# Weights of three phases loaded into their own buffers during the phase ahead

## What was changed

The weights of `si`, `so` and `rw` get buffers and one semaphore each that live outside the phases. Their loads are issued by SyncE in the phase ahead: those of `si` in `ff` behind the first data load, those of `so` in `sc` behind the copy of the selection table, those of `rw` in `so` behind the first residual load. The waits of the engines for the weights stay where they were.

```diff
+class Ahead:
+    def __init__(self, nc, keep, tag):
+        self.nc, self.keep, self.tag = nc, keep, tag
+        self.loaded = nc.alloc_semaphore(f"{tag}_weights_loaded")
+        self.loads = []
+    def sb(self, name, shape, *copies):
+        t = self.keep.enter_context(self.nc.sbuf_tensor(f"{self.tag}_{name}", shape, F32))
+        self.loads += [(dst(t), src) for dst, src in copies]
+        return t
+    def load(self, sp):
+        for dst, src in self.loads:
+            sp.dma_start(dst, src, allow_slow_non_contiguous=True).then_inc(self.loaded, 16)
...
 # fp4_phase, SyncE
             sp.dma_start(xin[:], x1_v[:, 0:2]).then_inc(s_x, 16)
+            ahead.load(sp)
             sp.wait_ge(s_xtaken, 1)
...
+def ssm_input_weights(nc, keep, sh, in_w, conv_w, conv_b, xp_w, dtp_w, dtp_b):
+    R, DI, KI = 2 * sh.S + 1, sh.DI, sh.KI
+    ahead = Ahead(nc, keep, "si")
+    whole = lambda t: t[:]
+    in_raw = ahead.sb("in_raw", [P, KI, sh.D], (whole, in_w[0:DI, :].rearrange("(m p) d -> p m d", p=P)))
...
+    dtb = ahead.sb("dtb", [P, DI], (whole, bcast_row(dtp_b, DI)))
+    return ahead, in_raw, xp_raw, cw, cb, dtw, dtb
...
 # ssm_input_phase
-        s_w = sem("weights_loaded")
+        s_w = ahead.loaded
+        ph.sems.append(s_w)
...
-            sp.dma_start(in_raw[:], in_w[0:DI, :].rearrange("(m p) d -> p m d", p=P)).then_inc(s_w, 16)
-            sp.dma_start(xp_raw[0:R - 1, :], xp_w[1:R, :]).then_inc(s_w, 16)
-            sp.dma_start(xp_raw[R - 1:R, :], xp_w[0:1, :]).then_inc(s_w, 16)
-            sp.dma_start(cw[:], conv_w.rearrange("(m p) a j -> p m (a j)", p=P)).then_inc(s_w, 16)
-            sp.dma_start(cb[:], conv_b.rearrange("(m p) -> p m", p=P), allow_slow_non_contiguous=True).then_inc(s_w, 16)
-            sp.dma_start(dtw[:], bcast_row(dtp_w.rearrange("d a -> (d a)"), DI)).then_inc(s_w, 16)
-            sp.dma_start(dtb[:], bcast_row(dtp_b, DI)).then_inc(s_w, 16)
-
             def channels(b):
...
 # ssm_scan_phase, SyncE
             sp.dma_start(sel[Q1:Q1 + KR, :], sel[0:KR, :]).then_inc(s_sel2, 16)
+            ahead.load(sp)
             schedule(sp, turn)
...
 # ssm_output_phase, SyncE
-            sp.dma_start(wz_raw[:], in_w[DI:2 * DI, :].rearrange("(m p) d -> p m d", p=P)).then_inc(s_w, 16)
-            sp.dma_start(wo_raw[:], out_w.rearrange("(o p) d -> p o d", p=P)).then_inc(s_w, 16)
-            for dst, src in ((g_bc, ln_g), (b_bc, ln_b), (d_bc, d_skip)):
-                sp.dma_start(dst[:], bcast_row(src, DI)).then_inc(s_w, 16)
-
...
             load_residual(0, 0)
+            next_ahead.load(sp)
             step(2, 0)
...
 # rwkv_phase, SyncE
-            for n, w in enumerate((w_r, w_k, w_v)):
-                sp.dma_start(w_raw[:, n], w.rearrange("(o p) i -> p o i", p=P)).then_inc(s_w, 16)
-            for n, m in enumerate((mu_r, mu_k)):
-                sp.dma_start(mu[:, n], m.rearrange("(k p) -> p k", p=P),
-                             allow_slow_non_contiguous=True).then_inc(s_w, 16)
             for w in range(2):
                 sp.dma_start(xin[:, w], x_v[w, :, 0]).then_inc(s_x[w], 16)
...
 # build
+        si_w = ssm_input_weights(nc, keep, sh, l1("in_proj_w"), l1("conv_w"), l1("conv_b"), l1("x_proj_w"),
+                                 l1("dt_proj_w"), l1("dt_proj_b"))
+        fp4_phase(nc, sh, ident, x1, f0("w_gate"), f0("w_up"), f0("w_down"), x2, si_w[0])
+        ssm_input_phase(nc, sh, ident, x2, si_w, u_tok, dt_parts, du_parts, bc)
+        so_w = ssm_output_weights(nc, keep, sh, l1("in_proj_w"), l1("ln_g"), l1("ln_b"), l1("D"), l1("out_proj_w"))
+        ssm_scan_phase(nc, sh, l1("A_log"), dt_parts, du_parts, bc, y, so_w[0])
+        rw_w = rwkv_weights(nc, keep, sh, f1("W_r"), f1("W_k"), f1("W_v"), f1("mu_r"), f1("mu_k"))
+        ssm_output_phase(nc, sh, ident, x2, y, u_tok, so_w, x3, rw_w[0])
+        rwkv_phase(nc, sh, ident, x3, rw_w, out)
```

More of the change, by code:

```diff
@@ L1018, in rescale, with fp4_phase @@
         return engine.tensor_tensor(self.blocks(dst), self.blocks(self.xn[:]), self.wide(self.scale), ALU.mult)
-def fp4_phase(nc, sh, ident, x1, w_gate, w_up, w_down, x2):
+def fp4_phase(nc, sh, ident, x1, w_gate, w_up, w_down, x2, ahead):
     identf, _ = ident
@@ L1415, with ssm_input_phase @@
 DT_MIN, DT_MAX = 1e-4, 10.0
-def ssm_input_phase(nc, sh, ident, x2, in_w, conv_w, conv_b, xp_w, dtp_w, dtp_b, u_tok, dt_parts, du_parts, bc):
+def ssm_input_weights(nc, keep, sh, in_w, conv_w, conv_b, xp_w, dtp_w, dtp_b):
[3 more added lines that the diff above has]
+    in_raw = ahead.sb("in_raw", [P, KI, sh.D], (whole, in_w[0:DI, :].rearrange("(m p) d -> p m d", p=P)))
+    xp_raw = ahead.sb("xp_raw", [R, DI], (lambda t: t[0:R - 1, :], xp_w[1:R, :]), (lambda t: t[R - 1:R, :], xp_w[0:1, :]))
+    cw = ahead.sb("cw", [P, KI, sh.CONV], (whole, conv_w.rearrange("(m p) a j -> p m (a j)", p=P)))
+    cb = ahead.sb("cb", [P, KI], (whole, conv_b.rearrange("(m p) -> p m", p=P)))
+    dtw = ahead.sb("dtw", [P, DI], (whole, bcast_row(dtp_w.rearrange("d a -> (d a)"), DI)))
+    dtb = ahead.sb("dtb", [P, DI], (whole, bcast_row(dtp_b, DI)))
+    return ahead, in_raw, xp_raw, cw, cb, dtw, dtb
+def ssm_input_phase(nc, sh, ident, x2, weights, u_tok, dt_parts, du_parts, bc):
     identf, _ = ident
@@ L1434, in ssm_input_phase @@
         sb, psum, sem = ph.sb, ph.psum, ph.sem
-        in_raw = sb("in_raw", [P, KI, D])
-        xp_raw = sb("xp_raw", [R, DI])
+        ahead, in_raw, xp_raw, cw, cb, dtw, dtb = weights
         inT = sb("inT", [P, KD, DI])
         xpT = sb("xpT", [P, KI, R])
[L1439 to L1442, removed]
         xb = sb("xb", [P, TB, D])
@@ L1815, with ssm_scan_phase @@
 DECAY_MIN = 2.0611536224385578e-09
-def ssm_scan_phase(nc, sh, A_log, dt_parts, du_parts, bc, y):
+def ssm_scan_phase(nc, sh, A_log, dt_parts, du_parts, bc, y, ahead):
     B, T, DI, S = sh.B, sh.T, sh.DI, sh.S
@@ L2118, in _, with ssm_output_weights, ssm_output_phase @@
                 turn(it, it % 2, it == 0, it == NI - 1)
-def ssm_output_phase(nc, sh, ident, x2, y, u_tok, in_w, ln_g, ln_b, d_skip, out_w, x3):
+def ssm_output_weights(nc, keep, sh, in_w, ln_g, ln_b, d_skip, out_w):
+    D, DI, KD, KI = sh.D, sh.DI, sh.KD, sh.KI
+    ahead = Ahead(nc, keep, "so")
+    whole = lambda t: t[:]
+    wz_raw = ahead.sb("wz_raw", [P, KI, D], (whole, in_w[DI:2 * DI, :].rearrange("(m p) d -> p m d", p=P)))
+    wo_raw = ahead.sb("wo_raw", [P, KD, DI], (whole, out_w.rearrange("(o p) d -> p o d", p=P)))
+    g_bc = ahead.sb("g_bc", [P, DI], (whole, bcast_row(ln_g, DI)))
+    b_bc = ahead.sb("b_bc", [P, DI], (whole, bcast_row(ln_b, DI)))
+    d_bc = ahead.sb("d_bc", [P, DI], (whole, bcast_row(d_skip, DI)))
+    return ahead, wz_raw, wo_raw, g_bc, b_bc, d_bc
+def ssm_output_phase(nc, sh, ident, x2, y, u_tok, weights, x3, next_ahead):
     identf, _ = ident
@@ L2130, in ssm_output_phase @@
         sb, psum, sem = ph.sb, ph.psum, ph.sem
-        wz_raw = sb("wz_raw", [P, KI, D])
-        wo_raw = sb("wo_raw", [P, KD, DI])
+        ahead, wz_raw, wo_raw, g_bc, b_bc, d_bc = weights
         wzT = sb("wzT", [P, KD, DI])
         woT = sb("woT", [P, KI, D])
-        g_bc = sb("g_bc", [P, DI])
-        b_bc = sb("b_bc", [P, DI])
-        d_bc = sb("d_bc", [P, DI])
         eps_col = sb("eps_col", [P, 1])
@@ L2487, in _, with rwkv_weights, rwkv_phase @@
             schedule(dve, first, step, last_steps)
-def rwkv_phase(nc, sh, ident, x3, w_r, w_k, w_v, mu_r, mu_k, out):
+def rwkv_weights(nc, keep, sh, w_r, w_k, w_v, mu_r, mu_k):
+    KD, D = sh.KD, sh.D
+    ahead = Ahead(nc, keep, "rw")
+    w_raw = ahead.sb("w_raw", [P, 3, KD, D], *[(lambda t, n=n: t[:, n], w.rearrange("(o p) i -> p o i", p=P))
+                                               for n, w in enumerate((w_r, w_k, w_v))])
+    mu = ahead.sb("mu", [P, 2, KD], *[(lambda t, n=n: t[:, n], m.rearrange("(k p) -> p k", p=P))
+                                      for n, m in enumerate((mu_r, mu_k))])
+    return ahead, w_raw, mu
+def rwkv_phase(nc, sh, ident, x3, weights, out):
     identf, _ = ident
@@ L2502, in rwkv_phase @@
         sb, psum, sem = ph.sb, ph.psum, ph.sem
-        w_raw = sb("w_raw", [P, 3, KD, D])
+        ahead, w_raw, mu = weights
         wT = sb("wT", [P, 3, KD, D])
-        mu = sb("mu", [P, 2, KD])
         om = sb("om", [P, 2, KD])
```

## What the kernel has to compute

```python
x = layernorm(x + hyperbolic_attention(x))           # 16 heads
x = layernorm(x + fp4_mlp(x, w_gate, w_up, w_down))
# state-space block, 512 channels, 16 states
xz = x @ in_proj_w.T; x_in, z = xz[..., :512], xz[..., 512:]
u = silu(conv1d(x_in, conv_w, 4 taps) + conv_b)
x_dbl = u @ x_proj_w.T                               # dt_raw, B, C
dt = clip(softplus(x_dbl[..., :1] @ dt_proj_w.T + dt_proj_b), 1e-4, 10)
y = selective_scan(u, dt, A, B, C)                   # 1024 steps, one after the other
y = (layernorm(y) * ln_g + ln_b + D * u) * silu(z)
x = layernorm(x + y @ out_proj_w.T)
# RWKV channel mix
xr, xk = mu_r * x + (1 - mu_r) * x_prev, mu_k * x + (1 - mu_k) * x_prev
x = layernorm(x + sigmoid(xr @ W_r.T) * (relu(xk @ W_k.T) ** 2 @ W_v.T))
```

## Where the time went without the edit

| | |
|---|---|
| median of 3 runs | 5931.76 us (5931.02 to 5932.26) |
| profiled execution's own time | 5937.43 us |
| its span | 5935.7 us |
| mean granted TensorE clock | 0.801 of full speed |
| busy TensorE / VectorE / ScalarE / GpSimd | 82% / 82% / 63% / 18% |
| TensorE weight loads | 35%, overlapped with its matmuls |
| queue of SyncE's transfers (q1) | 181190 packets, 252.90 MB, 13.7% of 16 engines' span |
| queue of ScalarE's transfers (q10) | 17408 packets, 16.78 MB, 0.8% |

### One profiled run, no edit

One profiled execution on the slowest core, in us unless ns is written; L12 is line 12 of the kernel. 1 busy time (PEld: TensorE's weight loads), 2 busy tenths in 40 slices (PEclk: granted clock), 3 DMA queues, 4 the chain that ended last, 5 costly groups with the idle time before them and its releaser, 6 DMA issues. The chain is left out here.

```text
span 5935.7 us, 94538 instructions
## 1 busy us (share of the span) xinstructions
PE 4865.7 (82%) x27420; PEld 2067.8 (35%) x27420; DVE 4843.8 (82%) x10599; ACT 3737.3 (63%) x5393; POOL 1094.7 (18%) x1593
## 2 busy tenths in 40 slices
PE   6979798998979797968999644438888888878877
PEld 3333433343333334325666322201111111115555
DVE  6767776868677677757888588879999999988878
ACT  5656656665656565643444477768888888875533
POOL 0001010100000000101111000014444444435511
PEclk7989999998989898979999866655555555559989
DMA  0000000000000000001111233331111111125522
GB/s 26 1 8 9 8 8 8 8 1 16 1 15 1 16 1 8 1 26 36 41 41 41 68 127 126 122 114 50 50 50 50 50 50 50 50 68 173 173 81 71
DMA packets 198912, 273.62 MB, mean 46 GB/s; under 512 B 13990, under 2 KB 157990, under 8 KB 192455
## 3 DMA queue, kind: packets, MB, share of 16 engines
q1 hardware_dynamic: 181190, 252.90, 13.7%
q10 hardware_dynamic: 17408, 16.78, 0.8%
HBM read 151.14 MB, written 118.49 MB: 45 GB/s over the span
## 5 line engine op out<-in xcount | busy, mean ns | idle before, releaser
L693 DVE TENSOR_REDUCE at_nmax<-at_ps_t 128x1 f32<-128x512 f32 x2048 | 1339.9, 686 | 360.3 <-PE at_ps_t L356 345.0
L518 ACT ACTIVATE at_probsT<-at_ps_s 128x1024 f32<-128x1024 f32 x1024 | 992.4, 1021 | 612.5 <-PE at_ps_s L388 612.5
L356 PE MATMUL at_ps_t<-at_qkT 108*128 108x512 bf16 x2048 | 829.3, 406 | 30.7 <-DVE at_nmax L693 18.3
L2103 DVE SCALAR_TENSOR_TENSOR sc_decayed<-sc_da,sc_state 128x256 f32<-128x256 f32 x2048 | 791.2, 440 | 7.9 <-ACT sc_da L2058 7.9
L2113 DVE CUSTOM_DVE_ANT_0 sc_state<-sc_xd,sc_decayed 128x256 f32<-128x256 f32 x2048 | 775.7, 428 | 1.5 <-DVE sc_decayed L2103 1.5
L2065 ACT ACTIVATE sc_xd<-sc_ps_du,sc_bt 128x512 f32<-128x512 f32 x1024 | 650.9, 693 | 176.9 <-PE sc_ps_du L2006 176.6
L1971 POOL TENSOR_SCALAR sc_xd<-sc_xd 128x1024 f32<-128x1024 f32 x512 | 533.1, 1041 | 803.9 <-ACT sc_xd L2065 803.9
L1995 PE MATMUL sc_da<-sc_parts,sc_sel 24*128 24x512 bf16 x1024 | 566.1, 609 | 119.8 <-DMA sc_sel<-sc_sel 83.5
L2006 PE MATMUL sc_ps_du<-sc_parts,sc_sel 24*128 24x512 bf16 x1024 | 565.1, 609 | 112.8 <-ACT sc_xd L2065 112.8
L378 PE MATMUL at_ps_s<-at_qkT 108*128 108x512 bf16 x2048 | 619.9, 385 | 17.3 <-ACT at_probsT L518 13.6
L2058 ACT ACTIVATE sc_da<-sc_da,sc_a_col 128x1024 f32<-128x1024 f32 x512 | 563.7, 1101 | 0.4 <-PE sc_da L1995 0.4
(11 more groups left out here) (311 smaller groups left out, 7609.9 us busy)
## 6 DMA issues: line engine op xcount, KB each, us to landing
dt_parts<-si_pt SPq DMA_DIRECT2D x64, 384.0 KB, 2.6
du_parts<-si_pu SPq DMA_DIRECT2D x64, 384.0 KB, 3.2
sc_parts<-dt_parts SPq DMA_DIRECT2D x128, 192.0 KB
sc_parts<-du_parts SPq DMA_DIRECT2D x128, 192.0 KB
u_tok<-si_ut SPq DMA_DIRECT2D x8, 2048.0 KB, 8.4
y<-sc_yo SPq DMA_DIRECT2D x256, 64.0 KB
so_yin<-y SPq DMA_DIRECT2D x32, 512.0 KB
so_uin<-u_tok SPq DMA_DIRECT2D x32, 512.0 KB
```

Of the source, the lines that this page charges most:

```text
L356: nc.tensor.matmul(ps_t[c][:], qkT[0:KP, hd, t * P:(t + 1) * P], qkT[0:KP, H + hd, c * HALF:(c + 1) * HALF], start=True, stop=True).then_i ...
L518: nc.scalar.activation(probsT[:, c % RING, :], ps_s[c % 2][:], ACT.Exp).then_inc(s_exp, 1)
L693: nc.vector.tensor_reduce(nmax[:, par, c, t:t + 1], ps_t[c][:], AX_X, ALU.max, negate=True).then_inc(s_max, 1)
L2103: nc.vector.scalar_tensor_tensor(decayed[:, ch], da[q % 2][:, j % 2, ch], DECAY_MIN, state[:, (j - 1) % SRING, ch], ALU.max, ALU.mult).the ...
```

## Measured

Change in run time: -0.28%.

| | before | after |
|---|---|---|
| median of 14 runs | 5931.83 us (5927.85 to 5940.05) | 5916.24 us (5910.2 to 5923.4) |
| ratio, 95% interval | | 0.9972 [0.9964, 0.9980] |
| profiled execution's own time | 5937.43 us | 5920.81 us |
| its span | 5935.7 us | 5919.1 us |
| mean granted TensorE clock | 0.801 | 0.802 |

The change makes the kernel 0.28% faster, 15.6 us by the medians. Since the phases are kept apart by barriers, the trace can be cut at their first instructions and every phase gets its own length. First the kernel before, then the kernel after, by the view of windows, for attention, `ff`, `si`, `sc`, `so` and `rw`. The columns are: stretch, its length in us, busy time and number of instructions of TensorE matmuls, weight loads, VectorE, ScalarE and GpSimd, then the granted clock, the share of the DMA engines and GB/s.

What follows compares the result with a forecast made beforehand. The prediction took three phase starts, where every engine waits for weights, as what the change acts on. Gains of 5.5, 8 and 5.5 us sum to 19, less 0.5 gives 18.5 us, so 5913 us; range 5906 to 5922 us.

Steps and rivals of the forecast that it cites:

- The three terms: Starts of SSM input, SSM output and RWKV: 5.5, 8 and 5.5 us won by weights loaded early, 19 us in sum.
- 0.5 us for the phases ahead: Phases ahead: 17 issues of about 0.45 us on SyncE and 3.7 MB of transfers, counted as 0.5 us lost.
- the term for the SSM output phase: Start of SSM output: x and y alone, 0.75 MB, take about 4 us while TensorE turns weights; 8 us won.
- the step from the statistics of y: Start of SSM output: statistics of y start 12.3 us after the first weight's issue; taken as basis for 8 us won.
- a phase's length after its first tile does not change: All three phases: each begins behind a barrier and keeps its length after the first tile, so all three gains count.
- The forecast's way to a slower kernel: Phases ahead, above all the scan: early weights queue ahead of refills, 19.5 us if lost in full, 5942 us; slower 0.04.

## Looking back

### Why the prediction was right

**The main cause.** Before, each of the three phases, SSM input (`si`), SSM output (`so`) and RWKV (`rw`), began with 6 to 10 us in which TensorE waited for the last weight, and then 3.2 to 4.2 us in which it turned (transposed) the weights, with the data tile waiting behind. In `si`, which began at 3305.17, and in `so`, which began at 5327.61, the waits of the kernel before ended so:

```profile
3313.23 1.97 PE L1558 MATMUL si_ps<-identf,si_in_raw 128*128 128x128 f32 x8 [14.56 <-DMA si_dtb<-in_L_attn_dt_proj_b]
5337.60 1.97 PE L2267 MATMUL so_ps_t<-identf,so_wz_raw 128*128 128x128 f32 x8 [16.18 <-DMA so_d_bc<-in_L_attn_D]
```

Now the weights lie there when the phase begins, and TensorE begins to turn them 0.03 to 0.04 us after its start. `si`, `so` and `rw` became 5.0, 4.85 and 6.0 us shorter, 15.9 us in one pair of traces against 15.6 us by the medians; nothing else of the program moved by more than its scatter. When TensorE was made to turn the weights only after the data had come, the kernel took 5923.87 us and 5.6 us of the 15.9 were lost, so 10.3 us come from the landing and 5.6 us from the turning. (The 5.6 us are net of the clock: in `si` the data was turned 3.4 us later, but the phase grew by 1.7 us only, since the first projection then ran at the full granted clock.) When the weights stayed in the phase and only the data was put ahead of them in the queue, the kernel took 5944.51 us, 11 us more than before, since the weights were still needed first and landed later.

**The three terms.** The forecast was 5913 us, from 5.5, 8 and 5.5 us for the three starts less 0.5 us for the phases ahead. Measured: 5.0, 4.85, 6.0 and nothing. The mechanism and two of the three terms were right; the term for the SSM output phase was too large by 3 us, and the time, 5916.24 us, lies 3 us above the forecast mostly for that reason.

There the step from the statistics of y was the wrong one to follow. They did start 7.7 us earlier relative to the phase. But what follows on VectorE also needs the skip term (D * u plus the norm's bias), which GpSimd makes from u; u is the third load in the queue, and GpSimd began only 5.6 us earlier (8.1 instead of 13.7 us after the start). Of the kernel before:

```profile
5341.30 1.27 POOL L2252 TENSOR_TENSOR so_skip<-so_uin,so_d_bc 128x512 f32<-128x512 f32 x1 [13.59 <-DMA so_uin<-u_tok]
```

Whether the loads issued right behind u, those of the second pair and the early weights of `rw`, slow it is not settled. With each phase loading its own weights as before and the early loads issued twice besides, GpSimd began 13.5 us after the start, no later than the 13.7 us before; but in the run with the turning held back, where the loads behind u happened to be issued 1.5 us later than with the change, it began at 7.1 instead of 8.1 us.

In the steady loop over pairs of 128 tokens the phase ran 6.2 us ahead of the old one: the load of the last pair was issued 316.1 us after the start instead of 322.2. Its tail, from there to the phase's end, then took 38.65 us instead of 37.3, which leaves the 4.85 us. The difference lies in the last sixteen matmuls of the output projection, before and after the change:

```profile
5675.75 5.19 PE L2309 MATMUL so_ps_o<-so_woT,so_gT 128*128 128x256 f32 x16 [3.23 <-ACT so_gT L2363]
...
5663.75 6.45 PE L2335 MATMUL so_ps_o<-so_woT,so_gT 128*128 128x256 f32 x16 [2.73 <-ACT so_gT L2389]
```

They begin while the granted clock is at 0.50, and it returns to 1.00 3.0 us after their start before the change and 5.6 us after it; the same sixteen matmuls of the pair before the last, at 1.00 throughout, take 3.62 us. In all six traces it is so: 5.2 us and a tail of 37.3 to 37.4 us in two, 6.2 to 6.45 us and a tail of 38.4 to 38.7 us in four. The two are the ones in which `so` starts with its weights first, as before; one of the four loads nothing early but has the data ahead of the weights. So the 1.3 us need no early load, but they may come with any other start of the phase; why the clock returns later there is not shown.

**What the first tile wins, the phase need not win.** The forecast took it that a phase's length after its first tile does not change. That held to a microsecond or so only. In the SSM input phase the first data tile is turned 6.1 us earlier, the first convolution starts 4.2 us earlier, and the phase is 5.0 us shorter. Between the first two numbers stands TensorE's clock. Two windows of 5 us of the kernel before, ending in the one where its first projection starts (3320.82), and two of the kernel after, where it starts at 3313.75 (the clock is the third column from the end):

```profile
3315.17:3320.17 5.00, 4.24 (x21) 3.73 (x20) 0.00 (x0) 2.66 (x6) 0.00 (x0) 0.50 0.02 7
3320.17:3325.17 5.00, 4.34 (x10) 2.01 (x11) 0.00 (x0) 1.70 (x3) 0.00 (x0) 1.00 0.70 213
```

```profile
3309.15:3314.15 5.00, 4.08 (x17) 3.69 (x18) 0.00 (x0) 2.35 (x4) 0.00 (x0) 0.50 0.01 1
3314.15:3319.15 5.00, 5.00 (x8) 1.99 (x8) 0.00 (x0) 0.59 (x1) 0.00 (x0) 0.66 0.66 208
```

Before, weights and data were turned nearly back to back, and the clock stood at 2.4 GHz when the projection began. After, the first four matmuls of the projection, 0.86 us from one to the next instead of 0.43, ran at 1.2 GHz. The Trainium skill, "TensorE: Matmul & The Clock Gate", Part 1, says that the throttled state is the default and that activity releases it. The trace agrees: 0.50 over the idle boundary, 1.00 only after TensorE had worked. But with extra transposes on TensorE, whose results nothing reads and which brought the clock back 3 us earlier, the phase kept its 634.1 us: the first convolution led by 1.0 us, the fetch of the third of the 8 data tiles by 0.5 and that of the last by less than 0.1 us. The change's own lead grew instead, from 4.2 us at the first convolution to 4.6 us at the fetch of the third tile and 5.0 us at that of the last. What the loop makes of a lead is thus not told by the first tile, and what paces it there stays open.

**The price that was feared.** The forecast's way to a slower kernel was that 17 issues and 3.7 MB of transfers would be paid for in the phases ahead, 19.5 us if in full. With these loads issued twice over into buffers that nothing reads, and each phase still loading its own weights, the kernel took 5933.36 us, 0.9998 of before [0.9988, 1.0008]. The issues fall into stretches where SyncE has nothing else to do: in the FP4 MLP phase (`ff`) the next data load is issued some 35 us after the last of them, in the scan 12 us, in `so` 5.5 us. The Trainium skill, "DMA: Bandwidth & Descriptors", Rules for kernel authors, advises this: issue early, compute, and wait late. This case's numbers agree with it.

### What to carry to other kernels

Where phases are kept apart by barriers, look at what the first engine waits for after each of them: weights that depend on nothing can come during the phase ahead, if buffers of their own fit, and this program, which starts three such phases, won 5 to 6 us at each. Load them early enough that their preparation (here the turning) runs behind the first data load too; putting the data ahead of them in the queue instead cost 11 us here. To price such a change, follow the slowest of the first tile's inputs, here in `so` the third data load in the queue, and not the first step that gets faster.

### What the runs showed of the hardware

Most issues on SyncE took 0.3 to 0.5 us, but in the batches at the start of a phase single ones took up to 2.51 us, as the sixth of the seven early loads in `ff` of the kernel after; the kernel before has such ones too, of 2.02 us in `ff` and 1.93 us in `so`:

```profile
2618.00 0.50 SPq L73 DMA_DIRECT2D si_cb<-in_L_attn_conv_b  x1
2618.55 2.51 SPq L73 DMA_DIRECT2D si_dtw<-in_L_attn_dt_proj_w  x1
2621.10 0.43 SPq L73 DMA_DIRECT2D si_dtb<-in_L_attn_dt_proj_b  x1
```

So 7 issues took 6.3 us there (2615.22 to 2621.53) and not the 3.15 us that 0.45 us each would give. It did no harm there, since SyncE had nothing to issue for the next 35 us; what makes single issues long is not shown. Runs of one kernel also scatter by nearly as much as the change is worth: 14 runs of before span 12 us, and attention alone, whose code is the same in all, spans 4.4 us over six traces. The lengths of `si`, `so` and `rw` repeat to 0.5 us, between the kernel before and the one with doubled early loads and between the kernel after and the one with extra transposes, and it is they that carry the reading.
